# Attention scores as three fp32r products instead of one fp32 product, in a pre-norm transformer block

## The chip, the cores and the metric

The kernel runs on one core of one Trainium2 chip. The metric is the device time of one execution in microseconds (us), given as the median of the runs and, for the rows of the trace, as the one execution that was profiled. TensorE does the matmuls and PE transposes, VectorE (DVE in the rows) and ScalarE (ACT) the elementwise work, Pool (GpSimd) elementwise work on SBUF, and SyncE (SP) issues most transfers.

## What is computed

The input is x of shape 2 x 1024 x 128 (two batches), all in fp32. It is layer-normalised, goes through causal attention with 16 heads of 64 columns and is added to x; a second layer norm and a top-2 mixture of eight experts follow. The mixture's result is only added for experts that get at most 320 rows; a flag that the kernel computes skips the whole branch where there is none, and the profiled execution does so. What matters here:

```python
qkv = einsum('btd,ed->bte', layernorm(x), qkv_w)
q, k, v = to_heads(split(qkv, 3))
q = q * cos + rotate_half(q) * sin
k = k * cos + rotate_half(k) * sin
scores = where(causal, einsum('bhqd,bhkd->bhqk', q, k) * 64 ** -0.5, -inf)
out = einsum('bhqk,bhkd->bhqd', softmax(scores), v)
x = x + einsum('bte,de->btd', out, out_w)
```

## The kernel before

The heads are worked on in 8 pairs, and each pair for the 2 batches, which gives 16 steps. One step holds these items, with the letters of the code. J0 to J3 project queries and keys of one half of the rows (512) each: three matmuls of fp32r (lines 981 to 983), since the rows and the weights have been split into a rounded part and a rest. A matmul on fp32 operands appears as two records in the trace, one on fp32r operands as one. V0 and V1 project the values (line 990). The rotary embedding follows on Pool: SP copies the rows into `qk_swap` with the halves of a head swapped (line 442, item W), Pool multiplies by cosine and sine (line 543) and adds both into `qk_r` (line 553). Item Scj makes the scores of 128 queries (block j of half c) against all keys up to them, 4c + j + 1 blocks of 128, for the two heads of the pair. Head 0 lies in partitions 0 to 63, head 1 in 64 to 127, so each score matmul uses 64 rows of the array, and their outputs go to different banks of `s_ps`, which has room for one item of c = 1 or two of c = 0. The code around the change, at lines 1004 to 1011:

```python
for hf in range(c + 1):
    width = min(4, n - 4 * hf) * P
    for h in HEADS:
        rows = slice(64 * h, 64 * h + 64)
        mm = nc.tensor.matmul(s_bank(c, j, h)[:, 512 * hf:512 * hf + width],
                              qk_r[rows, b % 2, c, 0, j * P:(j + 1) * P],
                              qk_r[rows, b % 2, hf, 1, 0:width], start=True, stop=True)
mm.then_inc(scores_ready[c], 1)
```

VectorE takes the maximum of each row of scores and writes the masked, negated scores to SBUF (line 791, one per head), ScalarE makes the exponentials with their sums (line 641). The probabilities are turned in two ways. For c = 0 and for blocks 0 and 1 of c = 1, items Tcjx transpose them on TensorE into a ring of three banks of PSUM (line 1021), and ScalarE (line 648) or VectorE (line 799) copies them to `pt`; which engine does so is fixed by the list the item stands in. For blocks 2 and 3 of c = 1, items Q on VectorE transpose 32 x 32 blocks (line 804) and sixteen transfers of SP regroup them (line 451, items X). P and Q items on TensorE multiply by the values (lines 1053 and 1035, 64 columns of the array for each head), ScalarE copies the result (line 653), Y items on TensorE make the output projection (line 1069, 64 rows), and VectorE scales it and adds it to y (line 819).

Every engine works through a list written out by hand, PE_ORDER, DVE_ORDER, ACT_ORDER and SP_ORDER (lines 54 to 71), once for each step, strictly in order; a "+" behind an item means that it belongs to the next step, a "-" to the one before. The list of before and of after stands in the diff. Semaphores with counts that follow from these lists hold the data dependencies: among others a score item waits until VectorE has read the banks it writes to and, where it is the first of its half, until `rope_ready` says that the rotated rows are there; J, T, V and Y items wait until the bank of the ring that they use has been emptied. The first pass over a list does only the "+" items of step 0, and a shorter last pass (PE_OVER, DVE_OVER) the remaining "-" items. The first step's rotary embedding is done by VectorE (lines 847 to 860), and the EXTRA tables place the rest of the layer norm, and at the end the gate, at certain items.

## Time and profile before

| what | value |
|---|---|
| median of 3 runs | 537.7 us (535.96 to 537.76) |
| profiled execution | 537.92 us |
| its span in the trace | 536.1 us |
| mean granted TensorE clock | 0.964 of full speed |
| TensorE matmuls busy | 490.8 us (92%) |
| VectorE busy | 425.1 us (79%) |
| ScalarE busy | 315.8 us (59%) |
| Pool busy | 252.3 us (47%) |

The span runs from the first to the last instruction of the trace; the execution's own time is 1.8 us longer. Busy time is the time covered by an engine's instructions. Matmuls overlap in the pipeline, so what a matmul costs is read from start to start, not from its duration. The clock is 1.0 for most of the span and lower in the first and the last slices.

### The profile page before, as it was taken

The page shows a single profiled execution, that of the slowest core. Times are in us where ns is not written, and L with a number is a line of the kernel's source. Part 1 is how long each engine was busy: PE and PEld are TensorE (multiplying, and loading weights), DVE is VectorE, ACT ScalarE, POOL GpSimd, SP SyncE. Part 2 cuts the span into 40 slices and gives each one's busy share as a digit, 9 for nine tenths or more (in the row PEclk, how much of TensorE's full clock was granted, in tenths as well). Part 3 has the DMA queues.
Part 4 walks back from the last instruction along what each step waited for, and adds up shares of the span by engine and source line. Part 5 has one row for each costly group of instructions (what it writes and reads, how often), then busy time and mean ns, then how long its engine had stood idle before and what let it go on. Part 6 is the DMA issues. An engine that isn't in the chain of part 4 may idle for free.

```text
span 536.1 us, 12621 instructions
## 1 busy us (share of the span) xinstructions
PE 490.8 (92%) x4066; PEld 340.3 (63%) x4066; DVE 425.1 (79%) x1367; ACT 315.8 (59%) x736; POOL 252.3 (47%) x149
## 2 busy tenths in 40 slices
PE   1668899999999999999999999999999999998682
PEld 0325566667676766766676767767666667665561
DVE  5859496979787888979697978788796969787757
ACT  1346665848395766657584848566665858384310
POOL 2605545381909272553629090826356371900445
PEclk9769999999999999999999999999999999999885
DMA  6103526171626253452618161624435160705120
GB/s 189 79 0 123 115 97 136 72 166 45 167 62 160 45 151 79 125 115 81 149 41 194 44 163 31 177 60 135 95 110 129 78 152 39 184 10 111 39 79 0
DMA packets 25928, 53.97 MB, mean 101 GB/s; under 512 B 5936, under 2 KB 13360, under 8 KB 25904
## 3 DMA queue, kind: packets, MB, share of 16 engines
q1 hardware_dynamic: 25040, 52.45, 37.8%
q10 hardware_dynamic: 864, 1.22, 0.7%
q8 instruction: 13, 0.21, 0.2%
q14 instruction: 11, 0.09, 0.1%
HBM read 4.36 MB, written 1.05 MB: 10 GB/s over the span
## 4 chain that ended last, share of the span: by engine, by line
PE 86%; DVE 6%; issue 4%; POOL 1%; ACT 1%; DMA 1%; POOLq 0%; DVEq 0%; ACTq 0%
PE s_ps L1008 25%; PE ring_ps L1021 14%; PE o_ps L1053 14%; PE o_ps L1035 10%; PE ring_ps L990 6%; PE ring_ps L1069 6%; PE ring_ps L981 3%; PE ring_ps L983 3%; PE ring_ps L982 3%; DVE by_block L804 1%; PE s_ps L942 1%; DVE pt L799 1%; PE s_ps L936 1%; DMA y<-in_x 1%; DVE y L819 1%
## 5 line engine op out<-in xcount | busy, mean ns | idle before, releaser
L791 DVE CUSTOM_DVE_ANT_0 p_head<-s_ps,mask 128x512 f32<-128x512 f32 (+7 forms) x256 | 186.5, 754 | 29.3 <-issue 29.2
L641 ACT ACTIVATE p_head<-p_head,neg_max 128x512 f32<-128x512 f32 (+7 forms) x256 | 195.4, 766 | 22.5 <-DVE neg_max L791 22.5
L543 POOL TENSOR_TENSOR qk<-qk,cos_s 128x1024 f32<-128x1024 f32 x30 | 71.1, 2371 | 217.3 <-DMA qk_swap<-qk 217.3
L1008 PE MATMUL s_ps<-qk_r 64*128 64x512 f32 (+3 forms) x768 | 159.1, 526 | 9.5 <-DVE neg_max L791 7.5
L1008 PEld LDWEIGHTS s_ps<-qk_r 64*128 64x128 f32 x768 | 66.7, 190 | 68.0 <-issue 58.5
L1021 PE MATMUL ring_ps<-ident,p_head 128*128 128x128 f32 x672 | 95.0, 278 | 4.7 <-DVE y L819 2.4
L653 ACT ACTIVATE o_t<-o_ps 128x512 f32<-128x512 f32 x32 | 19.1, 597 | 124.6 <-PE o_ps L1053 124.6
L1021 PEld LDWEIGHTS ring_ps<-ident,p_head 128*128 128x128 f32 x672 | 75.4, 141 | 26.5 <-issue 11.7
L819 DVE SCALAR_TENSOR_TENSOR y<-ring_ps,inv_sum,y 128x128 f32<-128x128 f32 x256 | 70.5, 344 | 17.4 <-PE ring_ps L1069 15.8
L799 DVE COPY pt<-ring_ps 128x512 f32<-128x512 f32 (+2 forms) x112 | 63.7, 602 | 20.4 <-PE ring_ps L1021 20.3
L1053 PE MATMUL o_ps<-pt,v 128*64 128x256 f32 (+3 forms) x640 | 79.5, 395 | 0.0
L553 POOL TENSOR_TENSOR qk_r<-qk,qk_swap 128x1024 f32<-128x1024 f32 x30 | 70.9, 2364 | 2.5
L804 DVE STREAM_TRANSPOSE by_block<-p_head 128x1024 f32<-128x1024 f32 x64 | 71.5, 1155 | 0.0
L543 POOL TENSOR_TENSOR qk_swap<-qk_swap,sin_s 128x1024 f32<-128x1024 f32 x30 | 71.0, 2366 | 0.0
L1053 PEld LDWEIGHTS o_ps<-pt,v 128*64 128x64 f32 x640 | 43.1, 137 | 38.8 <-issue 24.8
L1035 PEld LDWEIGHTS o_ps<-regrouped,v 128*64 128x64 f32 x960 | 53.2, 139 | 11.6 <-issue 10.1
L1035 PE MATMUL o_ps<-regrouped,v 128*64 128x128 f32 x960 | 57.1, 278 | 0.0
L648 ACT ACTIVATE pt<-ring_ps 128x512 f32<-128x512 f32 (+1 forms) x80 | 42.2, 549 | 24.1 <-PE ring_ps L1021 24.1
L641 ACT ACTIVATION_READ_ACCUMULATOR p_head<-p_head,neg_max 128x1 f32 x256 | 48.8, 191 | 0.0
L622 ACT ACTIVATE qk<-ring_ps 128x512 f32<-128x512 f32 x64 | 38.1, 596 | 9.1 <-PE ring_ps L983 6.9
L790 DVE MEMSET scored<- 128x1 f32 x256 | 15.1, 59 | 31.8 <-PE s_ps L1008 31.1
L1069 PE MATMUL ring_ps<-w_out,o_t 64*128 64x128 f32 x512 | 35.2, 277 | 4.0 <-DVE pt L799 2.0
(92 smaller groups left out, 376.8 us busy)
## 6 DMA issues: line engine op xcount, KB each, us to landing
regrouped<-by_block SPq DMA_DIRECT2D x256, 120.0 KB, 2.3
qk_swap<-qk SPq DMA_DIRECT2D x64, 256.0 KB, 2.4
y<-in_x SPq DMA_DIRECT2D x4, 256.0 KB, 7.4
w_qk<-in_qkv_wT SPq DMA_DIRECT2D x8, 128.0 KB, 2.1
out_y<-y SPq DMA_DIRECT2D x1, 1024.0 KB, 6.0
cos_s<-in_cos ACTq DMA_DIRECT2D x1, 512.0 KB, 4.4
sin_s<-in_sin ACTq DMA_DIRECT2D x1, 512.0 KB, 6.1
w_v<-in_qkv_wT SPq DMA_DIRECT2D x8, 64.0 KB, 1.9
```

Of the source, the lines that this page charges most:

```text
L543: pool.tensor_tensor(dst[:, hf, :, :], dst[:, hf, :, :], rotary(tab, hf), ALU.mult).then_inc(rope_part, 1)
L553: pool.tensor_tensor(qk_r[:, b % 2, hf, :, :], qk[:, hf, :, :], qk_swap[:, hf, :, :], ALU.add).then_inc(rope_ready, 1)
L641: nc.scalar.activation(rows, rows, ACT.Exp, scale=-1.0, bias=neg_max[:, n:n + 1], accum_out=row_sum[:, b % 2, c, h, j:j + 1]).then_inc(pro ...
L791: nc.vector.tensor_tensor_reduce(probs[c][h][:, p_off(c, j):p_off(c, j) + w], s_bank(c, j, h)[:, 0:w], mask[:, 8 * P - w:8 * P], -1.0, 3.4 ...
L799: nc.vector.tensor_copy(out_rows, in_rows).then_inc(pt_dve[c], 1)
L804: nc.vector.transpose(by_block[TRAIN[j]][:, :, blocks(j, h), :].rearrange("p i k q -> p k i q"), probs[1][h][:, p_off(1, j):p_off(1, j + 1 ...
L819: ins = nc.vector.scalar_tensor_tensor(out=rows, in0=bank(PE_ITEM["Y", c] + (h,))[:, j * P:(j + 1) * P], scalar=inv_sum[:, c, h, j:j + 1], ...
L1008: mm = nc.tensor.matmul(s_bank(c, j, h)[:, 512 * hf:512 * hf + width], qk_r[rows, b % 2, c, 0, j * P:(j + 1) * P], qk_r[rows, b % 2, hf, 1 ...
L1021: mm = nc.tensor.transpose(bank(item)[:, n * P:(n + 1) * P], probs[c][h][:, o:o + P], ident[:, :])
L1035: mm = nc.tensor.matmul(o_ps[64 * h:64 * h + 64, j * P:(j + 1) * P], v[:, b % 2, ki, 64 * h:64 * h + 64], regrouped[TRAIN[j]][:, :, blocks ...
L1053: mm = nc.tensor.matmul(o_ps[64 * h:64 * h + 64, first_col:cols], v[:, b % 2, ki, 64 * h:64 * h + 64], pt[c][:, h, ki, first_col:cols], st ...
L1069: mm = nc.tensor.matmul(bank(item + (h,))[:, j * P:(j + 1) * P], o_t[rows, c, j * P:(j + 1) * P], w_out[rows, :], start=True, stop=True)
```

## The change

The rotated rows are kept in two parts, `qk_hi`, rounded to fp32r, and `qk_lo`, the rest, also fp32r. Pool now adds cosine and sine part in place into `qk`; ScalarE rounds that into `qk_hi` (new items H0 and H1), and Pool subtracts to get `qk_lo`. Each score block is the sum of three fp32r products: rounded with rounded, rounded queries with the keys' rest, the queries' rest with rounded keys. A width of 128 columns is raised to 256 (the added columns are not read). For the first step VectorE makes the rest. The orders of TensorE, VectorE, ScalarE and SP are other ones, and with them the engine that copies some transposed blocks: VectorE gets T000, T100, T101, T110 and T111, ScalarE gets T112.

```diff
@@ -52,22 +52,23 @@
 SWAPS = 2
 
 PE_ORDER = items("""
-    S12 T110- J1+ T100- J0+ T112- T031 T102- S10 T021 T111- J3+ J2+ T030 T010 S11 P10- P12- P14- V0
-    V1 T020 T101 T000 S03+ S02+ Y0- S01+ P00 P02 S00+ Y1- S13+ Q13 Q12
+    J0+ J1+ T101- T020 J2+ S12 J3+ T010 P10- P12- P14- S11 V0 V1 T000 T031 T021 T030 S10 Y0- P00 P02
+    S01+ S00+ T111 T112 T100 T110 T102 S02+ Y1- S03+ Q12 Q13 S13+
 """)
 
 DVE_ORDER = items("""
-    S030+ S031+ S020+ S011+ S021+ Y01- S010+ S001+ S000+ Y10- S130+ S131+ Y00- Y11- S121+ S120+
-    Q130+ T112 T102 T031+ S101+ T021+ S100+ Q120+ Q131+ Q121+ S111+ T030+ T010+ S110+ T020+
+    S000+ S001+ T111 S011+ T100 T102 S010+ Y10- S021+ T110 S031+ S030+ S020+ Y11- S130+ S131+ T101
+    T020+ Q130+ S121+ S120+ Q131+ Q121+ Q120+ T010+ S110+ T000+ S111+ T021+ T031+ T030+ S100+ S101+
+    Y00 Y01
 """)
 
 ACT_ORDER = items("""
-    S010 S021 T110- J1+ T100- J0+ S121 S120 T111- S001 J3+ J2+ S101 P1- S020 V0 V1 T000 T101 S100 P0
-    S110 S030+ S111 S011+ S130+ S131+ S000+ S031+
+    J0+ J1+ S130 J2+ S131 J3+ S001 S121 S120 V0 V1 P1- H0+ S111 S101 S110 S100 T112 S010+ P0 H1+
+    S011+ S021+ S020+ S031+ S030+ S000+
 """)
 
 SP_ORDER = items("""
-    W0+ W1+ A0 X00 X01 A1- X02 X03 A2
+    W0+ W1+ A0 X00 A1- X01 X02 X03 A2
 """)
 
 
@@ -153,12 +154,12 @@
     return out
 
 
-PE_EXTRA = {"first": placed("S00+: XT2 XT3", "Q12: XD0"), "over": placed("Y1-: GT0 GT1 GL0 GT2 GL1")}
+PE_EXTRA = {"first": placed("S03+: XT2 XT3", "S13+: XD0"), "over": placed("Y1-: GT0 GT1 GL0 GT2 GL1")}
 PE_LAST = [i for i in PE_ORDER if i[0] != "Q" or i[1]]
-PE_OVER = items("T110- T100- T112- T102- T111- Y0- Q13- Q12- P10- P12- P14- Y1-")
-ACT_EXTRA = {"first": placed("S030+: XC2 XC3"), "over": placed("P1-: GC0 GC1 GC2")}
-DVE_EXTRA = {"first": placed("S021+: XR1", "S000+: XL2 XL3"), "last": placed("Y11-: GN0"), "over": placed("Y00-: GN1")}
-DVE_OVER = items("Y01- Y00- Y10- Y11-")
+PE_OVER = items("T101- Y0- Q12- Q13- P10- P12- P14- Y1-")
+ACT_EXTRA = {"first": placed("S010+: XC2 XC3"), "over": placed("P1-: GC0 GC1 GC2")}
+DVE_EXTRA = {"first": placed("S021+: XR1", "S031+: XQ1", "S020+: XL2 XL3"), "last": placed("Y11-: GN0", "Y01: GN1")}
+DVE_OVER = items("Y10- Y11-")
 
 
 def attention_moe_kernel(nc, x, qkv_wT, out_wT, gate_wT, w1T, b1T, w2T, b2, cos, sin, ident_in, mask_in, lower_in, out):
@@ -216,7 +217,8 @@
         qk = sb("qk", [P, 2, 2, HALF])
         qk_swap = sb("qk_swap", [P, 2, 2, HALF])
 
-        qk_r = sb("qk_r", [P, 2, 2, 2, HALF])
+        qk_hi = sb("qk_hi", [P, 2, 2, 2, HALF], F32R)
+        qk_lo = sb("qk_lo", [P, 2, 2, 2, HALF], F32R)
         v = sb("v", [P, 2, QT, P])
 
         probs = [[sb(f"p{c}_head{h}", [P, [1280, 3328][c]]) for h in HEADS] for c in range(2)]
@@ -230,6 +232,7 @@
         o_t = sb("o_t", [P, 2, 512])
         consts = sb("consts", [P, 2])
         p0, p1 = probs[0][0], probs[1][0]
+        rows_0 = probs[1][1][:, 0:2048].rearrange("p (f k n) -> p f k n", f=2, k=2)
 
         xn_at = [p1[:, 0:2048].rearrange("p (t d) -> p t d", d=D),
                  qk[:, :, :, :].rearrange("p f k (t d) -> p (f k t) d", d=D)]
@@ -267,6 +270,8 @@
         proj_done = sem("proj_done")
         qkv_ready = sem("qkv_ready")
         rope_part = sem("rope_part")
+        rope_sum = sem("rope_sum")
+        rope_hi = sem("rope_hi")
         rope_ready = sem("rope_ready")
         swapped = [sem(f"swapped_half{hf}") for hf in range(2)]
         v_done = sem("v_done")
@@ -542,16 +547,27 @@
                 def times(dst, tab, hf):
                     pool.tensor_tensor(dst[:, hf, :, :], dst[:, hf, :, :], rotary(tab, hf), ALU.mult).then_inc(rope_part, 1)
 
-                for hf in range(2):
-
-                    pool.wait_ge(swapped[hf], 16 * at(SWAPS, p, b, SWAPS))
-                    times(qk, cos_s, hf)
-                    times(qk_swap, sin_s, hf)
-                    if hf == 0:
-                        await_step(pool, scores_ready[1], 4, p, b - 2, 4)
+                def add(hf):
                     pool.wait_ge(rope_part, at(4, p, b, 2 * hf + 2))
-                    pool.tensor_tensor(qk_r[:, b % 2, hf, :, :], qk[:, hf, :, :], qk_swap[:, hf, :, :],
-                                       ALU.add).then_inc(rope_ready, 1)
+                    pool.tensor_tensor(qk[:, hf, :, :], qk[:, hf, :, :], qk_swap[:, hf, :, :],
+                                       ALU.add).then_inc(rope_sum, 1)
+
+                def rest(hf):
+                    pool.wait_ge(rope_hi, at(2, p, b, hf + 1))
+                    pool.tensor_tensor(qk_lo[:, b % 2, hf, :, :], qk[:, hf, :, :], qk_hi[:, b % 2, hf, :, :],
+                                       ALU.subtract).then_inc(rope_ready, 1)
+
+                pool.wait_ge(swapped[0], 16 * at(SWAPS, p, b, SWAPS))
+                times(qk, cos_s, 0)
+                times(qk_swap, sin_s, 0)
+                add(0)
+                pool.wait_ge(swapped[1], 16 * at(SWAPS, p, b, SWAPS))
+                times(qk, cos_s, 1)
+                await_step(pool, scores_ready[1], 4, p, b - 2, 4)
+                rest(0)
+                times(qk_swap, sin_s, 1)
+                add(1)
+                rest(1)
 
             def split_weights(p):
 
@@ -630,6 +646,14 @@
                 nc.scalar.activation(v[:, b % 2, 4 * hf:4 * hf + 4, :], bank(PE_ITEM["V", hf]).rearrange(
                     "p (t d) -> p t d", d=P), ACT.Copy).then_inc(v_ready, 1)
 
+            def rounded(p, b, hf):
+
+                rows = rows_0 if isinstance(p, int) and 2 * p + b == 0 else qk
+                if hf == 0:
+                    await_step(act, scores_ready[1], 4, p, b - 2, 4)
+                act.wait_ge(rope_sum, at(2, p, b, hf + 1))
+                nc.scalar.activation(qk_hi[:, b % 2, hf, :, :], rows[:, hf, :, :], ACT.Copy).then_inc(rope_hi, 1)
+
             def exps(p, b, c, j, h):
                 w = KEY_BLOCKS[c, j] * P
                 if EXP_RANK[c, j, h] == 1:
@@ -662,6 +686,8 @@
                     project(p, b, item[2])
                 elif item[0] == "V":
                     values(p, b, item)
+                elif item[0] == "H":
+                    rounded(p, b, item[2])
                 elif item[0] == "P":
                     heads_out(p, b, item[2])
                 elif item[0] == "XC":
@@ -835,6 +861,8 @@
                     xn_rest(item[2], (o_ps[:, :], ring_ps[:, 0, :])[item[2] - 2])
                 elif item[0] == "XR":
                     sine_first(item[2])
+                elif item[0] == "XQ":
+                    rest_first(item[2])
                 elif item[0] == "GN":
 
                     for c in range(2):
@@ -847,7 +875,7 @@
             def cosine_first(hf):
 
                 dve.wait_ge(qkv_ready, 2 * hf + 2)
-                nc.vector.tensor_tensor(qk_r[:, 0, hf, :, :], qk[:, hf, :, :], rotary(cos_s, hf),
+                nc.vector.tensor_tensor(rows_0[:, hf, :, :], qk[:, hf, :, :], rotary(cos_s, hf),
                                         ALU.mult).then_inc(rope_part, 1)
 
             def sine_first(hf):
@@ -856,8 +884,14 @@
                 nc.vector.tensor_tensor(qk_swap[:, hf, :, :], qk_swap[:, hf, :, :], rotary(sin_s, hf),
                                         ALU.mult).then_inc(rope_part, 1)
                 dve.wait_ge(rope_part, 2 * hf + 2)
-                nc.vector.tensor_tensor(qk_r[:, 0, hf, :, :], qk_r[:, 0, hf, :, :], qk_swap[:, hf, :, :],
-                                        ALU.add).then_inc(rope_ready, 1)
+                nc.vector.tensor_tensor(rows_0[:, hf, :, :], rows_0[:, hf, :, :], qk_swap[:, hf, :, :],
+                                        ALU.add).then_inc(rope_sum, 1)
+
+            def rest_first(hf):
+
+                dve.wait_ge(rope_hi, hf + 1)
+                nc.vector.tensor_tensor(qk_lo[:, 0, hf, :, :], rows_0[:, hf, :, :], qk_hi[:, 0, hf, :, :],
+                                        ALU.subtract).then_inc(rope_ready, 1)
 
             nc.vector.memset(ones[:, :], 1.0).then_inc(const_ready, 1)
             nc.vector.memset(mask[:, 0:7 * P], 0.0).then_inc(const_ready, 1)
@@ -876,6 +910,7 @@
             cosine_first(0)
             sine_first(0)
             cosine_first(1)
+            rest_first(0)
             dve.wait_ge(load_c, 32)
             dve.wait_ge(const_ready, 2)
             run(dve, DVE_ORDER, step, DVE_EXTRA, None, DVE_OVER)
@@ -1002,12 +1037,13 @@
 
                     pe.wait_ge(rope_ready, at(2, p, b, c + 1))
                 for hf in range(c + 1):
-                    width = min(4, n - 4 * hf) * P
-                    for h in HEADS:
-                        rows = slice(64 * h, 64 * h + 64)
-                        mm = nc.tensor.matmul(s_bank(c, j, h)[:, 512 * hf:512 * hf + width],
-                                              qk_r[rows, b % 2, c, 0, j * P:(j + 1) * P],
-                                              qk_r[rows, b % 2, hf, 1, 0:width], start=True, stop=True)
+                    width = max(2, min(4, n - 4 * hf)) * P
+                    for q, k in ((qk_hi, qk_hi), (qk_hi, qk_lo), (qk_lo, qk_hi)):
+                        for h in HEADS:
+                            rows = slice(64 * h, 64 * h + 64)
+                            mm = nc.tensor.matmul(s_bank(c, j, h)[:, 512 * hf:512 * hf + width],
+                                                  q[rows, b % 2, c, 0, j * P:(j + 1) * P],
+                                                  k[rows, b % 2, hf, 1, 0:width], start=q is k, stop=q is qk_lo)
                 mm.then_inc(scores_ready[c], 1)
 
             def turn(p, b, item):
```

## Rows read from the trace of the kernel before

**Rows 1.** The chain by engine (page), and a stretch: PE, PEld, DVE, ACT, POOL, clock, DMA.
```profile
PE 86%; DVE 6%; issue 4%; POOL 1%; ACT 1%; DMA 1%; POOLq 0%; DVEq 0%; ACTq 0%
...
100.00:130.00 30.00, 29.94 (x258) 20.91 (x257) 24.94 (x79) 19.91 (x47) 15.37 (x8) 1.00 0.42 109
```

**Rows 2.** VectorE's waits from 200 to 429 us: total, times, longest.
```profile
DVE scored L790 <- PE s_ps L1008: 10.2, 16, 0.7
DVE pt L799 <- PE ring_ps L1021: 9.7, 7, 1.4
```

**Rows 3.** Timeline of TensorE, 200 to 240 us: start, length, operation, instructions.
```profile
200.06 1.77 PE L1008 MATMUL s_ps<-qk_r 64*128 64x512 f32 x8
201.67 1.06 PE L1069 MATMUL ring_ps<-w_out,o_t 64*128 64x128 f32 x16
...
208.66 3.50 PE L1035 MATMUL o_ps<-regrouped,v 128*64 128x128 f32 x60
212.09 1.77 PE L1008 MATMUL s_ps<-qk_r 64*128 64x512 f32 x8
213.79 0.66 PE L1021 MATMUL ring_ps<-ident,p_head 128*128 128x128 f32 x4
214.20 0.47 PE L981 MATMUL ring_ps<-xnT_hi,w_hi 128*128 128x512 f32 x1
214.52 0.39 PE L982 MATMUL ring_ps<-xnT_lo,w_hi 128*128 128x512 f32 x1
214.75 0.40 PE L983 MATMUL ring_ps<-xnT_hi,w_lo 128*128 128x512 f32 x1
...
222.02 1.56 PE L1008 MATMUL s_ps<-qk_r 64*128 64x512 f32 x8
223.51 2.60 PE L1053 MATMUL o_ps<-pt,v 128*64 128x256 f32 x24
226.04 2.05 PE L990 MATMUL ring_ps<-w_v,xnT 128*128 128x128 f32 x16
...
229.28 1.77 PE L1008 MATMUL s_ps<-qk_r 64*128 64x512 f32 x8
```

**Rows 4.** Timeline of TensorE's weight loads in S12.
```profile
212.09 0.30 PEld L1008 LDWEIGHTS s_ps<-qk_r 64*128 64x128 f32 x4 [0.17 <-issue]
212.62 0.19 PEld L1008 LDWEIGHTS s_ps<-qk_r 64*128 64x128 f32 x2 [0.23 <-issue]
```

**Rows 5.** Timeline of VectorE, three copies from the ring (T112, T102, T031).
```profile
217.25 1.58 DVE L799 COPY pt<-ring_ps 128x512 f32<-128x512 f32 x3
```

**Rows 6.** Groups by line and form, whole run: busy us, mean ns, idle before.
```profile
L804 DVE STREAM_TRANSPOSE by_block<-p_head 128x1024 f32<-128x1024 f32 x32 | 39.1, 1221 | 0.0
...
L791 DVE CUSTOM_DVE_ANT_0 p_head<-s_ps,mask 128x1024 f32<-128x1024 f32 x32 | 38.0, 1222 | 2.7 <-issue 2.7
...
L563 POOL TENSOR_TENSOR w_lo<-w_qk,w_hi 128x256 fp32r<-128x256 f32 x8 | 5.8, 729 | 0.6
...
L610 ACT ACTIVATE xnT_hi<-s_ps 128x512 fp32r<-128x512 f32 x2 | 1.2, 598 | 6.1 <-PE s_ps L936 6.1
```

**Rows 7.** Timeline of ScalarE, Pool and SP's queue, 216 to 236 us.
```profile
216.34 0.60 ACT L622 ACTIVATE qk<-ring_ps 128x512 f32<-128x512 f32 x1
...
219.96 2.38 POOL L543 TENSOR_TENSOR qk<-qk,cos_s 128x1024 f32<-128x1024 f32 x1 [14.99 <-DMA qk_swap<-qk]
...
224.13 10.10 SPq L451 DMA_DIRECT2D regrouped<-by_block  x16
```

**Rows 8.** DMA issues by line (page): KB each, us to landing.
```profile
regrouped<-by_block SPq DMA_DIRECT2D x256, 120.0 KB, 2.3
```

**Rows 9.** Timeline of TensorE, first scores, first S13, and the last pass.
```profile
22.28 3.36 PE L1008 MATMUL s_ps<-qk_r 64*128 64x512 f32 x8 [1.93 <-DVE qk_r L859]
...
31.34 3.78 PE L1008 MATMUL s_ps<-qk_r 64*128 64x512 f32 x8 [1.68 <-DVE neg_max L791]
...
499.70 2.55 PE L1021 MATMUL ring_ps<-ident,p_head 128*128 128x128 f32 x18 [2.36 <-DVE y L819]
```

## The prediction

> **What bounds the kernel now.** I read the chain that ended last first: TensorE carries 86% of it, VectorE 6% [rows 1]. Then a stretch of the steady part: in 30 us TensorE is busy for 29.94, VectorE for 24.94, ScalarE for 19.91 and Pool for 15.37, at a full granted clock [rows 1]. So there TensorE sets the pace, and a microsecond taken from its queue comes off the time, as long as nobody makes it wait. VectorE is the next one: its waits are mostly for TensorE [rows 2], and add up to 30 - 24.94 = 5.06 us in 30. Last I read TensorE's timeline by item [rows 3]. The same item begins at 200.06 and at 229.28, so a step (one head pair of one batch) takes 29.22 us; there are 16.
>
> From these rows I take three prices. S11 goes over 768 columns for each of two heads and takes 223.51 - 222.02 = 1.49 us; S12 has 896 columns and takes 1.70. The 128 columns between them cost 0.21 us or 1.64 ns each, 3.9 cycles at 2.4 GHz, for both heads together. Four cycles a column give 1.28 and 1.49 us, so each visit to the 64-row items costs 0.21 more. S03 and S02, which are followed by another 64-row item, take 1.61 for 896 columns: 0.12 of the 0.21 is on entry and 0.09 on leaving. An fp32r product of 512 columns over all 128 rows goes from 214.52 to 214.75, 0.23 us, against 0.213 at one cycle a column: 0.017 each on top. The first fp32r product after fp32 transposes takes 0.32, so 0.09 is lost there.
>
> **The two heads' products run side by side.** Sixteen 64-row matmuls of 128 columns (line 1069) take 1.06 us, sixteen 128-row ones (line 990) 2.05 [rows 3], and two weight loads of the scores lie in 0.19 us together [rows 4]. All those are fp32; no row shows a 64-row fp32r product.
>
> **The scores.** Removed: per step 1280 columns for the first half of the queries and 3328 for the second, 4608 per head at 4 cycles / 2.4 GHz = 7.68 us. Added: three products with at least 256 columns each, so 1408 + 2048 + 1408 = 4864, times three is 14592 column passes, 6.08 us at one cycle with the heads beside each other, and 36 pairs at 0.017 = 0.61: 6.69 us. Difference -0.99. Bounds: if a pair costs no more than the fp32 ones (nothing on top) it is -1.6; if the heads run one after the other it is +5.7. I take -0.99, because the 128-row fp32r row is the nearest for the rate, and the 64-row fp32 rows for the overlap.
>
> **TensorE's order.** Before, a step visits the 64-row form five times, the 64-column form three times and the full form three times. After: six, three and four. The extra two cost one 0.21 and one entry of about 0.1, +0.3. J0, J1 and J3 now follow one another or a score item, where J1, J0 and J3 each followed transposes: two times 0.09 less, -0.2. S03 now stands behind Y1, fp32 in the same form: +0.1, from zero to 0.12. The sum is -0.99 + 0.3 - 0.2 + 0.1 = -0.8 us a step, **-12.8 us** for sixteen.
>
> **VectorE.** Seven copies of turned probabilities become eleven: T100, T101, T110, T111 of 512 columns and T000 of 256 come over, T112 of 512 leaves, 1792 columns more. Three copies with 1280 columns take 1.58 us [rows 5], so +2.2 us a step. Busy time was 24.94/30 x 29.22 = 24.3; it becomes 26.5 in a step of 28.4. It hides, with 1.9 us left instead of 4.9. Two of its places are tight. S10 on TensorE needs S111's maximum, which in the new order stands behind T000's copy; adding both queues puts its end within 0.1 us of S10's turn. Y00 and Y01, moved behind S101, free the banks of T112 and T100 about 0.9 us ahead of these.
>
> **ScalarE.** Four copies of 512 and T000 leave, T112 and the two roundings of 1024 columns come. A rounding of 512 columns takes 598 ns [rows 6]; twice that, 1.2 us, is the upper end and 1.0 the lower, where the fixed part is paid once. The busy time stays near 19.4 us, and 9 us are free. But H0 and H1 are waits in an ordered queue. Behind H0 stand the exponentials of S111 to S100, whose first reader on TensorE (T111) comes 6 us later; behind H1 stand five exponentials whose first reader, T020, comes 5 us later. Both roundings stand behind work that ends close to the time when their sums are ready, so they cost nothing there.
>
> **Pool.** Six operations of 2.38 us become eight, 19 us of 28.4, so its load is no bound, but its chain is. From the end of J1's copy (216.94) to Pool's first product (219.96) it takes 3.0 us with the swap [rows 7]. Adding the items in the new order (J 0.7 to 0.9, four transposes 0.41, P10 to P14 2.53, both V 1.9, a Y 0.95, both Q 3.43 [rows 3], P00 and P02 2.3 by their 1280 columns, scores as above) puts J1's copy at 2.3 us after the start of J0, Pool's start at 5.3, the first rest after five operations at 17.3, and the second after eight and a rounding at 25.6. TensorE wants them for S01 at 17.5 and for S13 at 26.5. So both are covered, by 0.2 and 0.9 us. A rest that costs as much per column as the weights' one (729 ns for 256 columns, 2.92 for 1024, [rows 6]) makes the first 0.3 late and the second 0.2: 0 to +0.3 a step.
>
> **The regrouped blocks.** Q12 waits for sixteen transfers, issued in 10.1 us [rows 7], the last 2.3 from its landing [rows 8], after VectorE's fourth block transpose. In the new order that ends a row of four maxima, four transposes (1.22 us for 1024 columns of either, seven eighths for 896 [rows 6]) and the copies T101 and T020 (1.1), 10.3 us from the end of S13. 10.3 + 10.1 + 2.3 = 22.7 against Q12 at 23.1: covered, by 0.4 us. On SP, A1 moves one group of transfers earlier and stands between the first and the second; its load (a 0.4 us issue every second step) waits for V1, done by then. W0, W1 and A0 stay ahead, long ready.
>
> **Ends.** In the first step S01 now waits not for the sum but for rounding and rest behind it, about 1.1 + 1.2 us after 22.28 [rows 9]; S13's rest stands behind copies on ScalarE, some 4 us later than the 31.34 of now. In return the first scores, which ran at a slow clock (3.36 us for what takes 1.77 later), shorten, and J0 and J1 fill the wait before S12: +2 in sum, from 0 to +4. At the end the transposes that stood behind a wait of 2.36 us at 499.70 [rows 9] move into the last full step: -2, from -4 to 0. Together zero.
>
> The profiled execution took 537.9 us, 0.2 above the median. 537.9 - 12.8 - 0.2 = 524.9: **525 us**. The ends of the small terms (waits +0.3 a step, pairs -0.6 a step, ends 4 us) give 515 to 533.
>
> **Rivals.** (a) *The queues around TensorE become late.* VectorE has 1.9 us left, the rope chain 0.2 and 0.9, the transfers 0.4. Against it: each is covered in the addition above. For it: five margins under 2 us in one loop, and any lateness is paid sixteen times. A lateness of 0.3 to 1 us a step, T or max copies first, gives 530 to 541. Chance 0.18; of that 0.07 still faster, 0.08 no change, 0.03 slower.
>
> (b) *Slower: the heads' fp32r products exclude one another.* Then 72 products of 0.23 or less stand in a row: 12.16 + 72 x 0.017 = 13.4 us instead of 7.68, +5.7, with the switches +5.9 a step: 537.9 + 94 = 632. It decides from the point where a pair of 512 columns needs over 0.25 us instead of 0.23, since 0.8 us are spread over 36 pairs. For it: no 64-row fp32r row. Against it: fp32 pairs overlap fully in the same rows, writing to the same two banks. Chance 0.12. That the smaller form runs at fp32's rate, so that the change does not do what it says, would show like it.
>
> (c) *Weight loads come out of hiding.* In the trace the loads of a next score pair begin at 212.62, while matmuls of the same rows run [rows 3, 4], and 0.23 us between fp32r products leaves no room for a load; only the first of a visit is exposed, at 0.12. If all 36 pairs paid 0.11, 30 more than now, it would be +3.3 - 0.8 = +2.5 a step, 578 us. Chance 0.03. The Trainium skill, TensorE: Matmul & The Clock Gate, Part 3, says that a load overlaps running matmuls only where the row group differs; by that rule this case would hold, and the trace does not agree with it.
>
> (d) *Better.* No 0.017 per pair, and shorter waits than now: 512 to 518. Chance 0.10.
>
> **How the numbers follow.** The forecast has 0.57. About 0.5% can be told from no change here, so faster ends at 535.0 and slower begins at 540.4. Faster: 0.57 + 0.07 + 0.10 = 0.74; no change 0.08; slower 0.12 + 0.03 + 0.03 = 0.18. The range reaches over (a) and most of (d), 514 to 541, and leaves out (b), (c) and the far ends, 0.2.
>
> **What would show it.** Right: 36 pairs a step with starts some 0.23 us apart at 512 columns and the two heads' starts a few ns apart; a step of 28.2 to 28.6 us; VectorE busy for 93% of a step; TensorE still busy over 99%. Wrong: starts of one pair 0.2 us apart (b); gaps of 0.1 us before every pair (c); idle time of TensorE before S01 or S13 released by Pool, before Q12 by the transfers, or before transposes by VectorE's copies (a).

## The result, and the profile after

The changed kernel takes 533.3 us (median of 7, 532.69 to 534.35) against 536.9 us for the kernel before (median of 7): a ratio of 0.9935, with a 95% interval from 0.9915 to 0.9955. It is faster, by about a quarter of what was forecast. The profiled execution took 532.92 us with a span of 531.1; before it was 537.92 with 536.1. The spans differ by 5.0 us, and the rest of this section says where they lie.

The chain of waits by engine, from the page of the changed kernel; beside it the table of one stretch of 28.84 us, a whole step, with the columns of [rows 1]:

```profile
PE 84%; ACT 4%; DVE 4%; POOL 4%; issue 3%; DMA 1%; SPq 0%; DVEq 0%; POOLq 0%; ACTq 0%
...
200.00:228.84 28.84, 28.59 (x276) 22.15 (x274) 26.28 (x82) 19.44 (x44) 18.75 (x9) 1.00 0.44 112
```

TensorE still sets the pace, at a full granted clock, but it is no longer busy without a gap: 0.25 us of the stretch are idle, where 30 us had 0.06 before [rows 1]. VectorE is busy for 91% of the step, Pool for 65%.

TensorE's timeline of the changed kernel: the first scores and the first S13, one steady step, and the last pass.

```profile
24.76 0.58 PE L1044 MATMUL s_ps<-qk_hi 64*128 64x256 f32 x2 [3.18 <-DVE qk_lo L893]
...
36.32 0.80 PE L1044 MATMUL s_ps<-qk_hi 64*128 64x512 f32 x2 [4.61 <-DVE neg_max L817]
...
211.66 0.49 PE L1016 MATMUL ring_ps<-xnT_hi,w_hi 128*128 128x512 f32 x1
...
213.14 0.93 PE L1057 MATMUL ring_ps<-ident,p_head 128*128 128x128 f32 x7
213.99 0.50 PE L1016 MATMUL ring_ps<-xnT_hi,w_hi 128*128 128x512 f32 x1
...
214.88 0.50 PE L1044 MATMUL s_ps<-qk_hi 64*128 64x512 f32 x2
215.22 0.39 PE L1044 MATMUL s_ps<-qk_lo,qk_hi 64*128 64x512 f32 x2
215.45 0.39 PE L1044 MATMUL s_ps<-qk_hi,qk_lo 64*128 64x512 f32 x2
215.68 0.34 PE L1044 MATMUL s_ps<-qk_hi 64*128 64x384 f32 x2
215.86 0.34 PE L1044 MATMUL s_ps<-qk_lo,qk_hi 64*128 64x384 f32 x2
...
221.44 2.05 PE L1025 MATMUL ring_ps<-w_v,xnT 128*128 128x128 f32 x16
223.32 0.82 PE L1057 MATMUL ring_ps<-ident,p_head 128*128 128x128 f32 x6
224.31 0.98 PE L1057 MATMUL ring_ps<-ident,p_head 128*128 128x128 f32 x7 [0.17 <-ACT v L646]
225.22 0.50 PE L1044 MATMUL s_ps<-qk_hi 64*128 64x512 f32 x2
...
235.29 3.50 PE L1071 MATMUL o_ps<-regrouped,v 128*64 128x128 f32 x60
238.84 0.50 PE L1044 MATMUL s_ps<-qk_hi 64*128 64x512 f32 x2
...
240.42 0.50 PE L1016 MATMUL ring_ps<-xnT_hi,w_hi 128*128 128x512 f32 x1
...
499.25 2.08 PE L1105 MATMUL ring_ps<-w_out,o_t 64*128 64x128 f32 x16 [4.25 <-issue]
501.26 4.63 PE L1071 MATMUL o_ps<-regrouped,v 128*64 128x128 f32 x60
```

**The step.** J0 starts at 211.66 and again at 240.42: 28.76 us. Steps alternate, and eight of them from P00 to P00 average 28.85 us; before they averaged 29.22 [rows 3]. **The pairs.** "x2" are the two heads of one product, whose starts lie a few ns apart. Pairs of 512 columns follow each other by 0.23 us (215.22, 215.45, 215.68), of 384 by 0.18, and the first of a visit by 0.34. S12 costs TensorE from 214.88 to 216.31, 1.43 us for 896 columns, where it was 1.70 [rows 3].

If the time from the start of each item to the start of the next is summed by kind over eight steps, in us per step:

```
            S      T      Y      Q      J      P      V     sum
before     8.92   5.05   1.85   3.43   3.25   4.83   1.89   29.22
after      7.85   5.55   1.97   3.57   3.19   4.83   1.89   28.85
           -1.07  +0.51  +0.12  +0.14  -0.07   0      0     -0.37
```

The scores gave back 1.07 us a step, and their neighbours took 0.70 of it. What they wait for is in TensorE's waits of the changed kernel, 200 to 429 us (eight steps; total us, times, longest):

```profile
PE ring_ps L1057 <- ACT v L646: 1.3, 8, 0.2
PEld s_ps L1044 <- DVE neg_max L817: 1.3, 8, 0.2
PEld ring_ps L1016 <- ACT qk L638: 1.3, 8, 0.2
PEld ring_ps L1057 <- DVE pt L825: 0.9, 4, 0.2
PEld ring_ps L1105 <- DVE pt L825: 0.7, 4, 0.2
```

Five small waits, none above 0.2 us, three of them in every step, the other two in every second: 5.5 us in eight steps, 0.69 a step. This is not the 0.70 of the table, for two reasons. A wait of the weight loads (PEld) is not lost in full where a matmul still runs beside it. And the kernel before had such waits too: below stand the largest one for a bank in its list for the same stretch, and its timeline at that place, the first product of J2 (220.26) behind the last of J3:

```profile
PEld ring_ps L981 <- DVE pt L799: 3.0, 8, 0.4
...
219.93 0.40 PE L983 MATMUL ring_ps<-xnT_hi,w_lo 128*128 128x512 f32 x1
220.26 0.49 PE L981 MATMUL ring_ps<-xnT_hi,w_hi 128*128 128x512 f32 x1
220.60 0.39 PE L982 MATMUL ring_ps<-xnT_lo,w_hi 128*128 128x512 f32 x1
```

The two distances are 0.67 us together, where two between such products are 0.46 (0.23 each, [rows 3]): J2 waited 0.2 us a step for VectorE's copy of T021. Read from start to start in this way, the waits of TensorE grew by about 0.34 us a step, not by 0.70: J2's went from 0.20 to 0.17, the one of the transposes behind V from 0.28 to 0.38, T110 (it needs the bank that T111's copy frees) has one of 0.17, where the transposes from T112 to T102 had 0.04, and S13 has a new one of 0.14. The rest of the 0.70 is the price of changing from one form of matmul to another in the new order, Y0 for example, which now stands ahead of the 64-column P00 instead of S01 and takes 1.08 us instead of 0.95. What stands behind the waits, except that of S13, is the ring of three PSUM banks: transposes (T), projections of q and k (J), V and Y all need the next bank, and that is free when ScalarE or VectorE has copied it out.

VectorE's timeline of the changed kernel at two of these places:

```profile
236.30 0.69 DVE L825 COPY pt<-ring_ps 128x512 f32<-128x512 f32 x1
...
238.63 0.08 DVE L817 DVE_READ_ACCUMULATOR2_ANT neg_max<- 128x1 f32 x1
...
494.80 1.12 DVE L845 SCALAR_TENSOR_TENSOR y<-ring_ps,inv_sum,y 128x128 f32<-128x128 f32 x4
496.02 1.65 DVE L732 BATCH_NORM_STATS2 stats<-y 128x6 f32<-128x128 f32 x8
497.70 0.64 DVE L732 BATCH_NORM_AGGREGATE mean_var<-stats 128x2 f32<-128x6 f32 x8
...
498.46 0.69 DVE L825 COPY pt<-ring_ps 128x512 f32<-128x512 f32 x1
```

**S13.** Its score bank is free when VectorE has the last maximum of the scores before, at 238.71; S13 starts at 238.84. The copy of T110 (236.30), which is new on this queue, stands ahead of the last three of these maxima. **The end.** Y0 of the last pass needs the bank that T101's copy frees. TensorE has it from 499.25, after 4.25 us of idle time, since the copy (498.46) stands behind the layer-norm statistics that follow Y11 on VectorE.

**The ends.** P00 of the first step starts at 53.78 instead of 57.0 (-3.2), although the first scores start later, at 24.76 and not 22.28, and S13 at 36.32 and not 31.34 [rows 9]. Fifteen steps from there take 432.4 us instead of 436.9 (-4.5; that is less than fifteen times 0.37, chiefly as the last step takes 28.05 instead of 27.55). From the last P00 to the end of the span it is 44.9 instead of 42.2 (+2.7). The sum is the 5.0 us of the spans.

### The profile page after: what moved, and what is told of

Its sections match the earlier page's. It is cut to its first block, busy times and chain, and to the rows that moved or that the text cites. A ratio compares the mean times of both kernels' runs of the same rounds, so it can differ in the third digit from the quotient of the medians.

```text
span 531.1 us, 13516 instructions
## 1 busy us (share of the span) xinstructions
PE 481.7 (91%) x4450; PEld 371.3 (70%) x4450; DVE 462.5 (87%) x1433; ACT 321.6 (61%) x704; POOL 325.2 (61%) x179
## 3 DMA queue, kind: packets, MB, share of 16 engines
HBM read 4.36 MB, written 1.05 MB: 10 GB/s over the span
## 4 chain that ended last, share of the span: by engine, by line
PE 84%; ACT 4%; DVE 4%; POOL 4%; issue 3%; DMA 1%; SPq 0%; DVEq 0%; POOLq 0%; ACTq 0%
PE s_ps L1044 24%; PE o_ps L1089 14%; PE ring_ps L1057 13%; PE o_ps L1071 11%; PE ring_ps L1105 6%; PE ring_ps L1025 5%; PE ring_ps L1016 5%; PE ring_ps L1018 3%; PE ring_ps L1017 3%; ACT v L646 1%; POOL qk L548 1%; PE s_ps L977 1%; ACT xnT L627 1%; PE s_ps L971 1%; DMA y<-in_x 1%
## 5 line engine op out<-in xcount | busy, mean ns | idle before, releaser
L665 ACT ACTIVATE p_head<-p_head,neg_max 128x256 f32<-128x256 f32 (+7 forms) x256 | 196.2, 768 | 84.8 <-DVE neg_max L817 83.7
L817 DVE CUSTOM_DVE_ANT_0 p_head<-s_ps,mask 128x128 f32<-128x128 f32 (+7 forms) x256 | 186.5, 753 | 3.3 <-issue 2.6
L825 DVE COPY pt<-ring_ps 128x512 f32<-128x512 f32 (+2 forms) x176 | 103.4, 610 | 8.5 <-PE ring_ps L1057 6.7
L557 POOL TENSOR_TENSOR qk_lo<-qk,qk_hi 128x1024 fp32r<-128x1024 f32 x30 | 71.4, 2380 | 34.8 <-ACT qk_hi L655 34.8
L1044 PE MATMUL s_ps<-qk_hi 64*128 64x512 f32 (+2 forms) x384 | 79.6, 409 | 13.3 <-DVE neg_max L817 8.5
L552 POOL TENSOR_TENSOR qk<-qk,qk_swap 128x1024 f32<-128x1024 f32 x30 | 71.0, 2368 | 2.4
L830 DVE STREAM_TRANSPOSE by_block<-p_head 128x1024 f32<-128x1024 f32 (+1 forms) x64 | 71.4, 1154 | 0.6 <-ACT p_head L665 0.6
L1044 PE MATMUL s_ps<-qk_lo,qk_hi 64*128 64x512 f32 (+2 forms) x384 | 68.4, 350 | 0.0
L1044 PE MATMUL s_ps<-qk_hi,qk_lo 64*128 64x512 f32 (+2 forms) x384 | 68.3, 349 | 0.0
L1044 PEld LDWEIGHTS s_ps<-qk_hi 64*128 64x128 f32 x384 | 37.2, 188 | 38.0 <-issue 21.5
```

Of the source, the lines that this page charges most:

```text
L552: pool.tensor_tensor(qk[:, hf, :, :], qk[:, hf, :, :], qk_swap[:, hf, :, :], ALU.add).then_inc(rope_sum, 1)
L557: pool.tensor_tensor(qk_lo[:, b % 2, hf, :, :], qk[:, hf, :, :], qk_hi[:, b % 2, hf, :, :], ALU.subtract).then_inc(rope_ready, 1)
L665: nc.scalar.activation(rows, rows, ACT.Exp, scale=-1.0, bias=neg_max[:, n:n + 1], accum_out=row_sum[:, b % 2, c, h, j:j + 1]).then_inc(pro ...
L817: nc.vector.tensor_tensor_reduce(probs[c][h][:, p_off(c, j):p_off(c, j) + w], s_bank(c, j, h)[:, 0:w], mask[:, 8 * P - w:8 * P], -1.0, 3.4 ...
L825: nc.vector.tensor_copy(out_rows, in_rows).then_inc(pt_dve[c], 1)
L830: nc.vector.transpose(by_block[TRAIN[j]][:, :, blocks(j, h), :].rearrange("p i k q -> p k i q"), probs[1][h][:, p_off(1, j):p_off(1, j + 1 ...
```

## The experiments

Twelve kernels, each an edit of the changed kernel. Times in brackets are of the kernel before in the same job; a kernel with one run has no interval.

**1. One fp32 product, all else as changed** (`e1_fp32_new_order`). It tells the products from the order of the queues.

```diff
-        qk_hi = sb("qk_hi", [P, 2, 2, 2, HALF], F32R)
+        qk_hi = sb("qk_hi", [P, 2, 2, 2, HALF])
...
-                    width = max(2, min(4, n - 4 * hf)) * P
-                    for q, k in ((qk_hi, qk_hi), (qk_hi, qk_lo), (qk_lo, qk_hi)):
+                    width = min(4, n - 4 * hf) * P
+                    for q, k in ((qk_hi, qk_hi),):
```

> The changed kernel with one fp32 product per score block again, at the old widths; rounding and rest are still made (the rest is read by nobody), and all orders are the new ones. Theory A, TensorE's own queue sets the step in the new order and the score items now take 7.88 us of it instead of 8.94: the step goes from 28.84 us to about 29.9, the time to about 550. Theory B, VectorE sets the step in the new order (26.3 us busy of 28.84): the longer scores are hidden in part and the step is 29.2 or less, the time 535 to 540.

Measured: 547.2 us (536.0), span 545.4, a step of 29.70. TensorE's timeline of this kernel, S12 as eight fp32 matmuls:

```profile
221.40 1.77 PE L1044 MATMUL s_ps<-qk_hi 64*128 64x512 f32 x8
223.10 0.50 PE L1016 MATMUL ring_ps<-xnT_hi,w_hi 128*128 128x512 f32 x1
```

S12 takes 223.10 - 221.40 = 1.70 us, as before the change. So the new order, with the rests and a copy where the rounding was (`qk_hi` is fp32 here), costs 29.70 - 29.22 = 0.48 us a step, and the three products win 29.70 - 28.85 = 0.85 a step and 545.4 - 531.1 = 14.3 us of span. The score items alone go from 8.86 to 7.85, 1.01: the gain of the prediction is there, and 0.14 of it goes straight into the wait of S13, since Q, which stands ahead of S13, rises from 3.43 to 3.57. This is close to Theory A.

**2. Two products in place of three** (`e2_two_products`). How much more could TensorE give?

```diff
-                    for q, k in ((qk_hi, qk_hi), (qk_hi, qk_lo), (qk_lo, qk_hi)):
+                    for q, k in ((qk_hi, qk_hi), (qk_hi, qk_lo)):
...
-                                                  k[rows, b % 2, hf, 1, 0:width], start=q is k, stop=q is qk_lo)
+                                                  k[rows, b % 2, hf, 1, 0:width], start=q is k, stop=k is qk_lo)
```

> The changed kernel without the third product (the queries' rest with the rounded keys is left out). 12 pairs a step fewer, 4864 columns at 2.4 GHz and 12 x 0.017 us: TensorE has 2.2 us less to do. Theory A (TensorE sets the step): the step goes from 28.84 to about 26.7, the time to about 498. Theory B (VectorE sets it): the step cannot fall much under VectorE's 26.3 us plus its order's waits, 28.0 to 28.6, the time 520 to 530.

Measured: 513.3 us (536.0), a step of 27.5, so 1.35 us less of the 2.2 that the products take. TensorE's waits of this kernel, 200 to 429 us:

```profile
PEld ring_ps L1105 <- DVE pt L825: 6.1, 16, 0.5
PEld s_ps L1044 <- POOL qk_lo L557: 5.4, 12, 0.6
...
PE s_ps L1044 <- DVE neg_max L817: 2.8, 9, 0.3
```

The result lies between the two theories. TensorE is the bound, but not alone: after 1.35 us VectorE (94.7% busy, 189.32 of 200 us) and Pool's rests hold it.

**3. The old orders** of TensorE, VectorE, ScalarE and SP, with the two roundings put in (`e3_old_order`).

```diff
 ACT_ORDER = items("""
+    S010 S021 T110- J1+ T100- J0+ S121 S120 T111- S001 J3+ J2+ S101 P1- S020 V0 V1 T000 T101 H0+ S100 P0
+    H1+ S110 S030+ S111 S011+ S130+ S131+ S000+ S031+
 """)
```

> The three products with rounding and rest, in the orders of the kernel before; H0 stands behind T101 and H1 behind P0 in ScalarE's order. Theory C, the longer chain of the rotary embedding (five Pool operations and a rounding to the first scores, eight to the last) needs the new order: S03 comes 13 us after J0's end, the chain takes 16; S13 comes 20 after, the chain takes 24. The step grows by about 3 us to 32, the time to about 580. Rival, the chain is covered in the old order too and the products alone give their 1.0 us a step: 520.

Measured: 686.5 us (536.0), a step of some 39 us. Waits of this kernel, 200 to 400 us:

```profile
PE s_ps L1043 <- POOL qk_lo L556: 35.1, 10, 4.3
...
POOL qk_lo L556 <- ACT qk_hi L654: 27.3, 10, 4.8
```

TensorE waits for Pool's rests, 3.5 us each time on average, and Pool for ScalarE's roundings, 2.7. The direction was as the theory of the long rope chain has it, the size larger than expected. The granted clock falls to a mean of 0.89 in that stretch, after idle time of TensorE that the changed kernel doesn't have. So the new order isn't an extra of this change: in the old one, with the roundings at the two places chosen here, the products are worth nothing. Other places for the roundings were not tried.

**4. All three products of one head, then of the other** (`e4_heads_apart`). Do the heads lie side by side only because they are issued in turns?

```diff
-                    for q, k in ((qk_hi, qk_hi), (qk_hi, qk_lo), (qk_lo, qk_hi)):
-                        for h in HEADS:
+                    for h in HEADS:
+                        for q, k in ((qk_hi, qk_hi), (qk_hi, qk_lo), (qk_lo, qk_hi)):
```

> The changed kernel with the loop over heads outside the loop over products, so that the three products of head 0 of a block are issued before those of head 1. Theory D, the two heads overlap only where they are issued one behind the other: most of the overlap goes, 72 products of 0.12 to 0.23 us stand nearly in a row, some 4 to 6 us a step more, 600 to 625 us. Rival, TensorE's queue starts the other head's products past the waiting ones: no difference, 533.

Measured: 533.6 us (536.0), a step of 28.88. TensorE's timeline of this kernel, S12:

```profile
215.43 0.50 PE L1044 MATMUL s_ps<-qk_hi 64*128 64x512 f32 x2
215.76 0.40 PE L1044 MATMUL s_ps<-qk_lo,qk_hi 64*128 64x512 f32 x2
215.99 0.40 PE L1044 MATMUL s_ps<-qk_hi,qk_lo 64*128 64x512 f32 x2
```

Each row is two matmuls of one kind of product, though the program issues three of one head and then three of the other, so the two are one of each head. The first two start at 215.425 and 215.435. The theory that the issue order makes the overlap falls.

**5. T101's copy ahead of the statistics** in the last pass (`e5_copy_before_stats`).

```diff
-"last": placed("Y11-: GN0", "Y01: GN1")}
+"last": placed("T101: GN0", "Y01: GN1")}
```

> The changed kernel, with the layer norm's statistics of eight tiles placed behind T101's copy instead of ahead of it in VectorE's last pass. Theory E, in the last pass TensorE's Y0 waits 4.25 us because its bank is freed by that copy, which stands behind 2.4 us of statistics: Y0's wait falls to about 1.8, the time by 2.4 to about 531. Rival, the statistics then hold up the gate at the end and the end does not move: 533.

Measured: 532.3 us (median of 6, 529.72 to 533.34), ratio 0.9932, interval 0.9910 to 0.9954. TensorE's timeline of this kernel, last pass:

```profile
496.41 1.74 PE L1105 MATMUL ring_ps<-w_out,o_t 64*128 64x128 f32 x16 [1.62 <-DVE y L845]
498.07 4.53 PE L1071 MATMUL o_ps<-regrouped,v 128*64 128x128 f32 x60
```

Y0's wait falls from 4.25 to 1.62 us, Q starts 3.2 us earlier, and the span is 527.9, 3.2 shorter. The cause of the long end is shown in the profiled executions. In the medians it is 1 us (the profiled execution is the fastest of the six), and the intervals of this kernel and of the changed one overlap.

**6. Another turn of the transposes behind V** (`e6_turn_order`): T030, which waits for nothing but V0, first.

```diff
-    ... V0 V1 T000 T031 T021 T030 S10 Y0- ...
+    ... V0 V1 T030 T031 T021 T000 S10 Y0- ...
```

VectorE's row is `S110+ S111+ T030+ T031+ T021+ T000+`: the copies follow the new turn, and S111's maximum goes ahead of all of them, so the edit changes two things.

> The changed kernel with T030, T031, T021, T000 in this order behind V1 on TensorE, and S111's maximum ahead of these copies on VectorE. Theory F, the third transposition behind V1 uses V1's bank and waits 0.33 us a step for ScalarE's copy; with eight transposes instead of six ahead of it 0.2 of that goes, and S10 gets its banks earlier: the step falls from 28.84 to about 28.6, the time to about 529. Rival, the copies behind S111 come later and hold up T000 or Y0 by as much: no change, 533.

Measured: 534.3 us (median of 10), ratio 0.9962, interval 0.9941 to 0.9982; a step of 28.77. The wait behind V1 is gone from the list, and T000 waits some 0.3 us for T030's copy: the edit moves the wait, as the rival had it.

**7. T110's copy on ScalarE** (`e7_copy_on_scalar`), as one of the five that it had before.

```diff
-    S000+ S001+ T111 S011+ T100 T102 S010+ Y10- S021+ T110 S031+ S030+ ...
+    S000+ S001+ T111 S011+ T100 T102 S010+ Y10- S021+ S031+ S030+ ...
...
-    ... H0+ S111 S101 S110 S100 T112 S010+ P0 H1+
+    ... H0+ S111 S101 S110 S100 T112 T110 S010+ P0 H1+
```

> The changed kernel with T110's copy on ScalarE, behind T112, instead of on VectorE. Theory G, VectorE, busy 26.3 us of 28.84 in its order, makes TensorE's small waits (S13 for a maximum, Y0 for a copy): with 0.6 us less the step falls by 0.2 to 0.3, the time to about 529. Rival, VectorE is not what TensorE waits for, and the copy delays the exponential of S010, P0 and the second rounding behind it on ScalarE: no change or up to 0.6 a step more, 533 to 543.

Measured: 531.7 us (median of 5, 530.97 to 532.70), ratio 0.9923, interval 0.9898 to 0.9947; a step of 28.72, 0.13 less. Q is back at 3.43, and Y stays at 1.97. With one copy less ahead of them the maxima end in time for S13: VectorE's load was part of the price, in one place and by 0.13 a step. The intervals of this kernel and of the changed one overlap; the 0.13 is read from the profiled executions.

**8. Score products of 128 columns where there are no more** (`e8_narrow`); the changed kernel fills them up to 256.

```diff
-                    width = max(2, min(4, n - 4 * hf)) * P
+                    width = min(4, n - 4 * hf) * P
```

> The changed kernel without raising the width to 256: S00 and the second half of S10 have 128 columns, six pairs a step. Theory H, an fp32r product of 128 columns runs at one cycle a column like the others: the pair is held by its weight load at 0.11 us instead of 0.117 and the time stays, 533. Rival, below 256 columns it runs at fp32's four cycles: 0.213 us a pair, +0.6 us a step, 543.

Measured: 533.3 us (536.6), a step of 28.79. TensorE's timeline of this kernel, one block of 128 columns:

```profile
230.20 0.22 PE L1044 MATMUL s_ps<-qk_hi 64*128 64x128 f32 x2
230.26 0.28 PE L1044 MATMUL s_ps<-qk_lo,qk_hi 64*128 64x128 f32 x2
230.37 0.27 PE L1044 MATMUL s_ps<-qk_hi,qk_lo 64*128 64x128 f32 x2
230.57 2.31 PE L1057 MATMUL ring_ps<-ident,p_head 128*128 128x128 f32 x18
```

The narrow pairs are 0.06 and 0.11 us apart and so no slower than the 0.12 of 256 columns. 0.06 us a step remain of it.

**9. V1 copied out in a quarter** (`e9_short_v_copy`), to take the wait behind it away.

```diff
-                nc.scalar.activation(v[:, b % 2, 4 * hf:4 * hf + 4, :], bank(PE_ITEM["V", hf]).rearrange(
+                tiles = 4 if hf == 0 or isinstance(p, int) else 1
+                nc.scalar.activation(v[:, b % 2, 4 * hf:4 * hf + tiles, :], bank(PE_ITEM["V", hf])[:, 0:tiles * P].rearrange(
```

> The changed kernel with V1's copy cut to 128 of its 512 columns in the twelve steps of the loop (three quarters of those values are left as they were). Theory F again: the transposes behind V1 wait 0.33 us a step for that copy; it gets 0.32 us shorter, so the loop's step falls from 28.85 to about 28.53, the time by 4 to about 529. Rival, another wait stands right behind this one: 28.7 or more, 531 to 533.

Measured: 533.1 us (536.2), a step of 28.84, no gain. TensorE's timeline of this kernel, behind V:

```profile
252.41 1.64 PE L1058 MATMUL ring_ps<-ident,p_head 128*128 128x128 f32 x13
254.20 0.50 PE L1045 MATMUL s_ps<-qk_hi 64*128 64x512 f32 x2
```

The thirteen transposes run through, where one was held for 0.17 us before. But S10 behind them starts only 0.11 earlier, 1.79 us after the first transpose instead of 225.22 - 223.32 = 1.90, as S111's maximum is its next condition: the wait of S10's loads for the maximum rises from 1.3 us in eight times to 3.0. The S items rise by 0.09 a step in return.

**10. The three edits that helped** (5, 7 and 8) together (`e10_three_edits`).

> The changed kernel with the statistics behind T101's copy, T110's copy on ScalarE and the narrow pairs at 128 columns. If the three are independent: 3.2 us at the end, 0.13 us a step from the copy and 0.05 a step from the widths, 6 us in all: 527 to 528. If the narrow pairs and the copy only move TensorE's wait to the transposes behind V1: 530.

Measured: 528.7 us (median of 5, 527.58 to 530.29), ratio 0.9854, interval 0.9827 to 0.9880: faster than both kernels. The step is 28.65, the span 526.9, 4.2 us shorter than the changed kernel's. Of these 3.8 lie behind the last P00: in this execution the second to fourth step take 29.1 to 29.9 us, so fifteen steps together save only 0.3.

**11. T030's copy on ScalarE as well** (`e11_four_edits`), behind H0, besides the three.

```diff
-    ... T010+ S110+ T000+ S111+ T021+ T031+ T030+ S100+ S101+
+    ... T010+ S110+ T000+ S111+ T021+ T031+ S100+ S101+
...
-    ... P1- H0+ S111 S101 S110 S100 T112 S010+ P0 H1+
+    ... P1- H0+ T030 S111 S101 S110 S100 T112 T110 S010+ P0 H1+
```

> As e10, with T030's copy also on ScalarE, behind H0, so that VectorE has 1.2 us a step less than in the changed kernel. Theory G: what is left of VectorE's part in TensorE's waits goes, 0.1 us a step, 1 to 2 us under e10. Rival: VectorE's lateness was gone with the first copy, and the time is that of e10, or the copy holds up S111's exponential and T111 waits: 0 to 2 us over e10.

Measured: 528.2 us (median of 5), ratio 0.9839, interval 0.9818 to 0.9859; a step of 28.65 again. A second copy taken from VectorE gives nothing that can be told.

**12. All known waits behind V away at once** (`e12_all_waits`): V1's short copy, S111's maximum ahead of the copies, T110's copy on ScalarE.

```diff
-    ... T010+ S110+ T000+ S111+ T021+ T031+ T030+ S100+ S101+
+    ... T010+ S110+ S111+ T000+ T031+ T021+ T030+ S100+ S101+
```

> The changed kernel with V1's copy cut as in e9 (three quarters of those values are left as they were in the loop), S111's maximum ahead of the copies of T000 to T030 on VectorE, and T110's copy on ScalarE, so that the waits of TensorE for V1's copy, for S111's maximum, and those of S13 and Y0 for VectorE are all made shorter at once. Theory I, TensorE's step of 28.85 us holds about 0.33 of the first two together and 0.26 of the last, and they only move while one of them is left: the loop's step falls to 28.2 to 28.4, the time to 524 to 527. Rival, a further wait paces the loop: 28.6 or more, as in e10, 530.

Measured: 529.4 us (537.2), a step of 28.66. TensorE's timeline of this kernel, behind V:

```profile
222.10 2.00 PE L1058 MATMUL ring_ps<-ident,p_head 128*128 128x128 f32 x13
224.03 0.50 PE L1045 MATMUL s_ps<-qk_hi 64*128 64x512 f32 x2
```

Neither V1's copy nor the maximum is in the list of TensorE's waits now, and yet the thirteen transposes take 2.00 us instead of the 1.64 of experiment 9, and S10 starts 1.93 us after the first: T030, the last block, waits some 0.3 us for T000's copy, which is later by the maximum that was put ahead of it. The rival holds. The wait of about 0.3 us behind V has now been behind three different things.

## Why the prediction was right in sign and wrong in size

**The scores: right.** Forecast -0.99 us a step; measured, with the order held fixed (experiment 1), -1.01 in the score items and -0.85 in the step. One pair of 512 columns costs 0.23 us and its two heads run together, as worked out from the 128-row fp32r row and the 64-row fp32 rows [rows 3].

**TensorE's order: this step failed.** It was put at +0.2 in sum (+0.3 for two visits, -0.2 for J, +0.1 for S03), for items that follow each other without waits, and VectorE's load was taken to hide. With the products held at fp32 the order cost 0.48 (experiment 1), 0.28 more than that, and with the faster products S13's wait of 0.14 came on top. Together these are 0.42 of the 0.43 us a step that are missing between -0.80 and -0.37. Three things were wrong in it:
- *The waits were put at nothing.* The sum of queues was made for S111's maximum, the rests, the transfers and Y, not for each bank of the ring and not for S13's maxima. The transposes behind V waited for its copy before too (nine of them and V took 229.28 - 226.04 = 3.24 us [rows 3]); thirteen and V take 225.22 - 221.44 = 3.78 now, 0.54 more, of which four transposes are 0.44 and 0.10 is more wait. T110's wait for T111's copy is 0.13 a step more than what stood there before. J2's wait of 0.17 for J1's copy on ScalarE takes the place of one of 0.20 for T021's. S13 waits for maxima behind T110's copy, 0.14 (experiment 7 takes it back). Together the waits grew by some 0.34; the 0.2 of them that don't hang on the faster products are in the 0.48.
- *The price of J was read from one side.* The first fp32r product after transposes does take 0.09 more. But the four transposes ahead of it in [rows 3] take 214.20 - 213.79 = 0.41, less than four of 0.109 (their distance inside a group) with any entry at all: the fp32r product starts 0.03 us after the last transpose, where another transpose would start 0.11 after it. The switch cost next to nothing before, so J after J could save next to nothing. The J items fell by 0.07 and not by 0.2, and would have risen without the end of their old wait.
- *The visits were priced too high.* Of the +0.3 and +0.1, a visit of 0.21 and S03's 0.1 fall on the score and Y items. In experiment 1 these took 10.80 us together, and 10.77 before: S02 and S03 did take 0.10 more, but S00 and S01 took 0.10 less, since S01 no longer stands behind Y0. Why the sixth visit is not seen was not taken apart.

Without its waits the new order cost about 0.48 - 0.20 = 0.28, near the forecast of 0.2. That is luck: the second and the third error go against each other.

**VectorE: busy as forecast, hidden not quite.** 26.28 us a step against 26.5. "Hides, with 1.9 us left" holds for the sum, not for the place: 0.13 a step came back when one copy left. S111's maximum was put within 0.1 us of S10's turn. It is the wait of 0.16 of the loads in the list, and costs nothing there: S10 starts 0.20 us after the last transpose, as it did before.

**ScalarE, Pool, transfers: covered as forecast, with one chain later.** A rounding takes 1.05 us, between the bounds of 1.0 and 1.2. Pool's timeline of the changed kernel, in the step whose J0 starts at 211.66:

```profile
217.00 2.38 POOL L548 TENSOR_TENSOR qk<-qk,cos_s 128x1024 f32<-128x1024 f32 x1 [7.50 <-DMA qk_swap<-qk]
...
226.46 2.40 POOL L557 TENSOR_TENSOR qk_lo<-qk,qk_hi 128x1024 fp32r<-128x1024 f32 x1
...
235.94 2.38 POOL L557 TENSOR_TENSOR qk_lo<-qk,qk_hi 128x1024 fp32r<-128x1024 f32 x1 [2.27 <-ACT qk_hi L655]
```

The chain starts 5.3 us after J0, as added up, and the first rest ends at 17.2 (forecast 17.3). The second ends at 26.7 instead of 25.6, as it waits for its rounding, still ahead of S13 at 27.2. So H1's rounding, put at no cost, makes Pool wait 2.27 us, but not TensorE. No wait of TensorE for a rest or a transfer is in the list (200 to 429 us); in the first steps there is one of 0.6 us for a rest and one of 0.4 of the loads for a transfer.

**The ends: near zero in sum, by luck.** Forecast +2 at the head and -2 at the tail; measured -3.2 and +2.7, each of the other sign. The head's gain was larger than its later start. The tail's transposes did leave, but T101's copy came behind the statistics on VectorE, in a pass that has nothing else for TensorE: experiment 5 shows it.

**The rivals.** Rival (a), late queues around TensorE, is what happened beside the forecast: in it were a lateness of 0.3 to 1 us a step, copies of T or maxima first, and 530 to 541 us; measured are waits of 0.34 and 533. Its chance of 0.18 looks too small: the five thin margins that it listed were those summed in the prediction, and the banks of the ring were not among them. Rival (b) is excluded by the distance of the pairs, 0.23 us, where it needed over 0.25. Rival (c) too: each pair loads two new weights into the same rows, and 0.23 us leave no room for a load in the open. The Trainium skill, TensorE: Matmul & The Clock Gate, Part 3, lets a load overlap only where the row group differs; these pairs do not agree.

**Open.** The best version has a step of 28.65, still 0.25 above the forecast. Behind V the same 0.3 us can be made to wait for V1's copy, for S111's maximum or for T000's copy (experiments 6, 9 and 12), so no one of them alone is its cause. That three banks in the ring, each with one copy ahead of its next use, are the common one is argued and not shown: a fourth bank wasn't tried. What makes the first step 3.2 us shorter was not taken apart. It isn't the clock alone: TensorE's granted clock from 20 to 40 us was 0.66 and 0.52 before and 1.00 in the changed kernel, but with 0.50 and 0.67 there (experiment 8) P00 starts at 53.97 too.

## What to carry to other kernels

When one engine carries 86% of the chain and is busy without a gap, a saving on it must be checked against every buffer that it shares, one turn of the ring at a time, and not only against the sum of its neighbours' busy time: here the products won 1.01 us a step, and of the 0.64 that was lost again about half lay in waits for banks and maxima. A price for switching between two kinds of instructions is the difference over both sides of the switch; one side alone gave 0.2 us that did not exist. If an edit removes a wait and the step stays the same, look in the same place for the next condition before taking away another engine's load.

## What the runs showed of the hardware that was not expected

Two matmuls of 64 rows each, in different halves of the array, need not be issued one behind the other to run side by side: with three of one head and then three of the other in the program, their first products still started 0.01 us apart (experiment 4). fp32r products of 128 columns were no slower than those of 256: pairs 0.06 and 0.11 us apart against 0.12 (experiment 8), so here the filling to 256 columns buys nothing.
